# Four PSUM banks for folded keys and values in a windowed attention kernel

### What is the reference?

```python
xn = group_norm(x, groups=32)
xw = windows_of_8x8(roll(xn, -4, -4))
xd = max_pool_2x2(xw)
q, k, v = xw @ Wq + bq, xd @ Wk + bk, xd @ Wv + bv
s = (q * 32 ** -0.5) @ k.T + relative_bias
p = softmax(where(shift_mask, -inf, s))
y = x + roll(unwindow((p @ v) @ Wo + bo), 4, 4)
```

### What was edited?

PSUM is 4,096 float32 columns wide, in eight banks of 512. The area for folded keys and values grows from three banks to four (columns 2048 to 4095). The heads are taken four and then two at a time instead of three and three, and the two waits of TensorE for its own matmuls (`p_row`) are gone. ScalarE moves the folded keys in two instructions, since they no longer lie side by side. The bank for this comes from the transposed probabilities, which now share bank 0 with the B part of the output: a transposition waits for the addition of the block two before, and the B part of `attend` waits for the low probabilities of the block after the one in hand. So the high and low probabilities are made one step earlier. The orders of ScalarE and VectorE change: the two parts of the folded values are taken apart, the exponentials stand between them on ScalarE, the totals and the reciprocal between them on VectorE, and VectorE's subtraction for keys and values (`low_keys_values`) comes last in the step.

```diff
--- before.py
+++ after.py
@@ -57,18 +57,35 @@
+P_T = 0
+P_N = P_T
 P_O = 256
 P_S = 1024
-P_T = 1536
-P_N = P_T
-P_K = 2048
-P_X = 2560
+P_K = 1536
+P_X = 2048
+BANK = 512
 PX = 256
-KEY_TRIPLES, KEY_SLOTS = ((2, 0, 1), (4, 5, 3)), (0, 4, 1, 5, 2, 3)
-VALUE_TRIPLES, VALUE_SLOTS = ((0, 2, 3), (4, 5, 1)), (0, 1, 2, 4, 3, 5)
+TURNS = ((0, 1, 2, 3), (4, 5))
+KEY_SLOTS = (0, 4, 1, 5, 2, 3)
+def key_columns(h):
+    slot = KEY_SLOTS.index(h)
+    return P_X + PX * (slot + slot // 4)
+VALUE_SLOTS = (2, 4, 3, 5, 0, 1)
+def value_columns(h):
+    return P_X + BANK * h if h < 4 else P_X + BANK * (h - 2) + PX
 def head_rows(h, base):
@@ -166,8 +183,14 @@
         v_half, v_pool = sem("v_half"), sem("v_pool")
         v_kv, v_fv, v_max, v_sum, v_inv, v_p, v_y = (
             sem(n) for n in ("v_kv", "v_fv", "v_max", "v_sum", "v_inv", "v_p", "v_y"))
-        p_kv, p_fk, p_fv, p_row, p_s, p_sub, p_t, p_av = (
-            sem(n) for n in ("p_kv", "p_fk", "p_fv", "p_row", "p_s", "p_sub", "p_t", "p_av"))
+        p_kv, p_fk, p_fv, p_s, p_sub, p_t, p_av = (
+            sem(n) for n in ("p_kv", "p_fk", "p_fv", "p_s", "p_sub", "p_t", "p_av"))
+        def folded_value_views():
+            late = acc(P_X + 2 * BANK, 2 * BANK).rearrange("p (s c) -> p s c", c=PX)
+            early = acc(P_X, 2 * BANK).rearrange("p (s c) -> p s c", c=BANK)
+            return (slice(0, 4), late[:, :, 0:C]), (slice(4, 6), early[:, :, 0:C])
         block = ctx.enter_context(nc.Block())
...
@@ -413,12 +435,11 @@
                 nc.vector.scalar_tensor_tensor(kv16[n % 2][:, 1], acc(P_K, KV), 1.0 / UP, kv16[n % 2][:, 0],
                                                ALU.mult, ALU.subtract).then_inc(v_kv, 1)
-            def low_folded_values(n):
+            def low_folded_values(n, part):
+                dve.wait_ge(a_fv, 2 * n + part + 1)
                 t = folded_v[n % 2]
-                for part, heads in enumerate((slice(0, 4), slice(4, 6))):
-                    dve.wait_ge(a_fv, 2 * n + part + 1)
-                    view = acc(P_X, HEADS * PX).rearrange("p (h c) -> p h c", c=PX)[:, heads, 0:C]
-                    nc.vector.tensor_tensor(t[:, heads, 1], view, t[:, heads, 0], ALU.subtract).then_inc(v_fv, 1)
+                heads, view = folded_value_views()[part]
+                nc.vector.tensor_tensor(t[:, heads, 1], view, t[:, heads, 0], ALU.subtract).then_inc(v_fv, 1)
             def pool_keys(n):
@@ -468,17 +489,19 @@
                     add_input(j - 3)
                 if inside(j):
                     maxima(j)
-                if inside(j - 2):
-                    low_probs(j - 2)
                 if inside(j + 4):
                     pool_keys(j + 4)
+                if inside(j - 1):
+                    low_probs(j - 1)
+                if inside(j + 1):
+                    low_folded_values(j + 1, 0)
                 if inside(j):
                     totals(j)
                     invert_totals(j)
+                if inside(j + 1):
+                    low_folded_values(j + 1, 1)
                 if inside(j + 2):
                     low_keys_values(j + 2)
-                if inside(j + 1):
-                    low_folded_values(j + 1)
         @block.scalar
         def _(act):
@@ -517,18 +540,19 @@
                 act.wait_ge(p_fk, n + 1)
                 if n >= 2:
                     act.wait_ge(p_s, n - 1)
-                nc.scalar.activation(folded_k[n % 2][:].rearrange("p h s (w n) -> p (h s) w n", n=NK),
-                                     acc(P_X, HEADS * PX).rearrange("p (s n w) -> p s w n", n=NK, w=WB),
-                                     ACT.Copy).then_inc(a_fk, 1)
-            def high_folded_values(n):
-                act.wait_ge(p_fv, n + 1)
-                if n >= 2:
-                    act.wait_ge(s_vw[(n - 2) % 3], 16 * HEADS * ((n - 2) // 3 + 1))
-                t = folded_v[n % 2]
-                for heads in (slice(0, 4), slice(4, 6)):
-                    view = acc(P_X, HEADS * PX).rearrange("p (h c) -> p h c", c=PX)[:, heads, 0:C]
-                    nc.scalar.activation(t[:, heads, 0], view, ACT.Copy).then_inc(a_fv, 1)
+                for slots, at in ((slice(0, 4), P_X), (slice(4, 6), P_X + 5 * PX)):
+                    view = acc(at, PX * (slots.stop - slots.start))
+                    last = nc.scalar.activation(folded_k[n % 2][:, slots].rearrange("p h s (w n) -> p (h s) w n", n=NK),
+                                                view.rearrange("p (s n w) -> p s w n", n=NK, w=WB), ACT.Copy)
+                last.then_inc(a_fk, 1)
+            def high_folded_values(n, part):
+                if part == 0:
+                    act.wait_ge(p_fv, n + 1)
+                    if n >= 2:
+                        act.wait_ge(s_vw[(n - 2) % 3], 16 * HEADS * ((n - 2) // 3 + 1))
+                heads, view = folded_value_views()[part]
+                nc.scalar.activation(folded_v[n % 2][:, heads, 0], view, ACT.Copy).then_inc(a_fv, 1)
             def exps(n):
                 act.wait_ge(p_sub, n + 1)
@@ -544,18 +568,20 @@
                 nc.scalar.activation(ph[n % 2][:], acc(P_T, TOK, slice(0, HK)), ACT.Copy).then_inc(a_p, 1)
             for j in range(-3, STEPS + 2):
-                if inside(j - 2):
-                    high_probs(j - 2)
                 if inside(j + 3):
                     high_keys(j + 3)
                 if inside(j + 1):
                     move_folded_keys(j + 1)
+                if inside(j - 1):
+                    high_probs(j - 1)
+                if inside(j + 1):
+                    high_folded_values(j + 1, 0)
                 if inside(j):
                     exps(j)
+                if inside(j + 1):
+                    high_folded_values(j + 1, 1)
                 if inside(j + 2):
                     high_keys_values(j + 2)
-                if inside(j + 1):
-                    high_folded_values(j + 1)
         @block.tensor
         def _(pe):
@@ -596,19 +622,15 @@
                 pe.wait_ge(v_kv, n + 1)
                 if n:
                     pe.wait_ge(v_fv, 2 * n)
-                for turn, triple in enumerate(KEY_TRIPLES):
+                for turn in TURNS:
                     for part in range(2):
                         for step, (sw, sk) in enumerate(terms):
-                            for h in triple:
+                            for h in turn:
                                 rows = head_rows(h, 0)
                                 slot, at = (0, 0) if h < 4 else (2, 256)
-                                if turn == 1 and h == KEY_TRIPLES[1][-1] and part == step == 0:
-                                    pe.wait_ge(p_row, 2 * n + 1)
-                                last = mm(acc(P_X + PX * KEY_SLOTS.index(h) + 128 * part, KEYS),
+                                last = mm(acc(key_columns(h) + 128 * part, KEYS),
                                           wq16[rows, slot + sw, 128 * part:128 * part + 128],
                                           kv[rows, sk, at:at + KEYS], start=step == 0, stop=step == 2)
-                                if h == KEY_TRIPLES[0][0] and part == 1 and step == 2:
-                                    last.then_inc(p_row, 1)
                 last.then_inc(p_fk, 1)
             def fold_values(n):
@@ -618,21 +640,16 @@
                 pe.wait_ge(a_fk, n + 1)
                 if n == 0:
                     pe.wait_ge(s_bias, 16 * 8)
-                for turn, triple in enumerate(VALUE_TRIPLES):
-                    for step in range(4):
-                        for h in triple:
+                for turn in TURNS:
+                    for h in turn:
+                        rows = head_rows(h, CB)
+                        mm(acc(value_columns(h), C), ones_pairs[rows], out_bias[rows], start=True)
+                    for step, (sw, sk) in enumerate(terms):
+                        for h in turn:
                             rows = head_rows(h, CB)
-                            o = acc(P_X + PX * VALUE_SLOTS.index(h), C)
-                            if step == 0:
-                                if turn == 1 and h == VALUE_TRIPLES[1][-1]:
-                                    pe.wait_ge(p_row, 2 * n + 2)
-                                mm(o, ones_pairs[rows], out_bias[rows], start=True)
-                                continue
-                            sw, sk = terms[step - 1]
                             slot, at = (0, 128) if h < 4 else (2, 256)
-                            last = mm(o, kv[rows, sk, at:at + KEYS], wo16[rows, slot + sw], stop=step == 3)
-                            if h == VALUE_TRIPLES[0][0] and step == 3:
-                                last.then_inc(p_row, 1)
+                            last = mm(acc(value_columns(h), C), kv[rows, sk, at:at + KEYS], wo16[rows, slot + sw],
+                                      stop=step == 2)
                 last.then_inc(p_fv, 1)
             def score_bias(n):
@@ -664,8 +681,8 @@
             def transpose_probs(n):
```

(9 more changed lines are left out.)

### Where does the old version spend its time?

One profiled execution on the slowest core, in us unless ns is written; L12 is line 12 of the kernel. 1 busy time (PEld: TensorE's weight loads), 2 busy tenths in 40 slices (PEclk: granted clock), 3 DMA queues, 4 the chain that ended last, 5 costly groups with the idle time before them and its releaser, 6 DMA issues.

```text
span 642.6 us, 25016 instructions; the slowest of 8 cores (626.0 to 642.6 us)
## 1 busy us (share of the span) xinstructions
PE 441.9 (69%) x10476; PEld 356.8 (56%) x10476; DVE 492.3 (77%) x862; ACT 276.2 (43%) x514; POOL 315.0 (49%) x618
## 2 busy tenths in 40 slices
PE   0000000000468998998999999989999999989994
PEld 0000000000256886876888878878788877768874
DVE  2679987778736886885888888878888878848764
ACT  0000000000037664664666656656666566546651
POOL 6000000000277775765676776766767767655610
PEclk9999999999969999997999999999999999979996
DMA  8999999999107787886798887797777979786664
GB/s 241 324 348 343 334 342 341 345 338 339 50 1 160 197 199 183 214 207 162 189 219 217 213 221 193 205 224 182 208 211 201 227 195 212 169 205 154 174 160 138
DMA packets 81875, 141.04 MB, mean 219 GB/s; under 512 B 9570, under 2 KB 58980, under 8 KB 75620
## 3 DMA queue, kind: packets, MB, share of 16 engines
q1 hardware_dynamic: 80640, 138.45, 77.6%
q10 hardware_dynamic: 1124, 1.01, 0.6%
HBM read 76.50 MB, written 25.17 MB: 158 GB/s over the span
## 4 chain that ended last, share of the span: by engine, by line
PE 66%; DMA 18%; DVE 9%; issue 3%; POOL 1%; ACT 1%; SPq 1%; DVEq 0%; POOLq 0%
PE ps L565 62%; DMA stat_x<-stat_source 18%; DVE stats L387 5%; PE ps L670 4%; DVE part L391 1%; DVE folded_v L421 1%; SPq L200 1%; DVE x_buf L463 1%; ACT folded_v L531 1%; ACT folded_k L520 0%; POOL z_b L269 0%; DVE pl L457 0%; POOL pooled_b L269 0%; POOL z_a L269 0%; POOL pooled_a L269 0%
## 5 line engine op out<-in xcount | busy, mean ns | idle before, releaser
L520 ACT ACTIVATE folded_k<-ps 128x1536 f32<-128x1536 f32 x64 | 92.9, 1452 | 135.9 <-PE ps L565 135.9
L387 DVE BATCH_NORM_STATS2 stats<-stat_x 128x6 f32<-128x512 f32 x192 | 117.3, 676 | 33.8 <-DMA stat_x<-stat_source 33.6
L421 DVE TENSOR_TENSOR folded_v<-ps,folded_v 128x768 f16<-128x768 f32 (+1 forms) x128 | 91.0, 752 | 26.1 <-ACT folded_v L531 26.1
L507 ACT ACTIVATE kh_a<-pooled_a 128x128 f16<-128x128 f32 x64 | 19.9, 311 | 172.7 <-POOL pooled_b L269 172.7
L565 PE MATMUL ps<-ph,vw 96*128 96x64 f16 (+1 forms) x2048 | 90.5, 198 | 2.8 <-DVE pl L457 1.7
L531 ACT ACTIVATE folded_v<-ps 128x768 f16<-128x768 f32 (+1 forms) x128 | 76.3, 648 | 32.6 <-PE ps L565 32.6
L565 PEld LDWEIGHTS ps<-ph,vw 96*128 96x128 f16 (+1 forms) x2048 | 75.8, 106 | 25.0 <-issue 23.0
L565 PE MATMUL ps<-pl,vw 96*128 96x64 f16 (+1 forms) x1024 | 84.7, 196 | 0.0
L565 PE MATMUL ps<-part,same_group 128*128 128x1 f32 x2 | 0.6, 362 | 119.9 <-DVE part L391 119.9
L269 POOL TENSOR_SCALAR pooled_a<-pooled,rstd,shift 128x128 f32<-128x128 f32 x64 | 29.0, 453 | 107.1 <-DVE pooled L433 107.1
L313 POOL TENSOR_TENSOR rstd<-spread,power 128x2 f32<-128x2 f32 x1 | 0.7, 720 | 155.8 <-DVE spread L403 155.8
(11 more groups left out here) (104 smaller groups left out, 1110.6 us busy)
## 6 DMA issues: line engine op xcount, KB each, us to landing
stat_x<-stat_source SPq DMA_DIRECT2D x48, 1024.0 KB, 22.0
vw<-folded_v SPq DMA_DIRECT2D x384, 96.0 KB, 3.6
x_buf<-x SPq DMA_DIRECT2D x64, 384.0 KB, 6.1
y<-x_buf SPq DMA_DIRECT2D x64, 384.0 KB, 4.3
wkv<-Wkv ACTq DMA_DIRECT2D x1, 384.0 KB, 13.0
wq<-Wqt ACTq DMA_DIRECT2D x1, 256.0 KB, 16.5
wo<-Wo ACTq DMA_DIRECT2D x1, 192.0 KB, 8.1
out_bias<-out_bias_hl ACTq DMA_DIRECT2D x8, 0.4 KB, 6.5
```

The lines of the kernel that those rows point to most:

```text
L387: last = nc.vector.bn_stats(stats[:, i * (CHUNK // BN) + b, :], stat_x[k][:, BN * b:BN * b + BN])
L421: nc.vector.tensor_tensor(t[:, heads, 1], view, t[:, heads, 0], ALU.subtract).then_inc(v_fv, 1)
L507: nc.scalar.activation(kh_a[k][:], pooled_a[k][:], ACT.Copy)
L520: nc.scalar.activation(folded_k[n % 2][:].rearrange("p h s (w n) -> p (h s) w n", n=NK), acc(P_X, HEADS * PX).rearrange("p (s n w) -> p s ...
```

### What were the times without the change?

| | |
|---|---|
| time, median of 3 runs | 646.77 us (640.69 to 647.31) |
| time of the profiled execution | 644.49 us |
| its span, slowest core | 642.6 us |
| spans of the 8 cores | 626.0 to 642.6 us |
| granted TensorE clock, by core | 0.972 to 0.983 |
| TensorE busy | 441.9 us, 69% of the span |
| VectorE busy | 492.3 us, 77% |
| ScalarE busy | 276.2 us, 43% |
| GpSimd busy | 315.0 us, 49% |
| TensorE's share of the chain that ended last | 66% |
| start of TensorE's next folded values after the key move of 405.15, by the timeline | 406.75 us |
| one reciprocal of VectorE (L453), mean in 300 to 600 us | 0.303 us |
| one exponential of ScalarE (L537), mean there | 0.485 us |
| one copy of the high probabilities, ScalarE (L544), mean there | 0.593 us |
| one subtraction of the low probabilities, VectorE (L457), mean there | 0.677 us |

### What was predicted before the run?

TensorE set the 6.55 us step; the change would make the loop through three engines the limit at 7.07 us. Taking 0.50 us more a step, 64 x 0.50 = 32 us, 646.8 + 32 = 679 us, between 657 and 694 us.

### Faster or slower?

Slower: a run takes 2.7% more time than it did.

The changed kernel takes 658.47 us (median of 4 runs, 655.96 to 661.23), beside 647.04 us for the kernel before (4 runs, 640.69 to 649.17). The ratio is 1.0268, with a 95% interval of 1.0218 to 1.0319: slower, by about 17 us. The ratio compares fast runs alone, so it is not the quotient of the two medians, which lie 11.4 us apart. The profiled execution took 660.83 us, and its slowest core spans 658.9 us.

The account below looks back on a forecast made before the run.

Parts of the forecast that it names:

- 0.50 us of spare time: Before the change, the next folded keys start 0.50 us later than the end of VectorE's subtraction would allow.
- The loop: From folded keys over ScalarE and VectorE back to folded keys: 6.55 - 0.50 - 0.35 + 0.07 + 1.2 + 0.1 = 7.07 us.
- The addition on VectorE: Totals 0.55, reciprocal 0.30, keys and values 0.50 us now follow the first folded-value subtraction; less overlap, 1.2 us.
- ScalarE's move of the folded keys in two instructions: On ScalarE, in the loop: the move as two instructions costs about 0.07 us more.
- The two removed waits of TensorE for itself: On TensorE: 0.18 us each, 0.35 us off the loop, at most 22 us off the kernel.
- TensorE's own path over the exponentials: TensorE's score bias waits for exponentials, now behind a folded-value copy on ScalarE: about 6.9 us a step.
- the multiplication by 64: Over all 64 steps, 0.50 us more each: 64 x 0.50 = 32 us added to 646.8 us.
- The other side: VectorE and ScalarE queues hide moved work; TensorE keeps most of 22 us: 628 us; faster by over 1%, chance 0.10.
- Four matmuls and then two, side by side: On TensorE: the 60 small matmuls, now four and two side by side, priced at nothing.

### Why was the prediction right in its direction and too high in its size?

The forecast was 679 us, between 657 and 694; the changed kernel took 658.5 us, 1.5 us inside the range.

**The main cause.** The change put VectorE's totals and reciprocal between the two parts of the folded-value subtraction and its keys-and-values subtraction last. The next folded keys need all of these, so the loop from the folded keys over ScalarE and VectorE back to them grew by more than its 0.50 us of spare time. The quiet step, the time between two steps' same instruction where nothing disturbs it, went from 6.50 to 6.95 us. Two runs show it: that VectorE order alone, put into the kernel before with its old banks, took 678.0 us beside 644.7 us (a step of 7.31 us); and the changed kernel with VectorE's totals behind the keys and values and ScalarE's exponentials ahead of the folded-value copies took 644.6 us, level with the kernel before. Right behind lies a second cause, ScalarE's order. With VectorE's order alone put right the changed kernel took 653.5 us and 6.80 us a step, held by the exponentials that stand behind a folded-value copy; with ScalarE's alone put right it took 656.9 us and still 6.95 us a step. Of the 0.45 us a step, VectorE's order alone gives back 0.15 and the two together 0.43.

**What held, step by step.**

- The loop was said to become 7.07 us long. It is 6.95 us in the changed kernel's trace, which is the step: from the folded keys to ScalarE's move 0.88, the move 1.51, to the folded values 0.15, to ScalarE's copy 0.88, to VectorE's subtraction 0.84, VectorE's part 2.64, to the next folded keys 0.05.
- The addition on VectorE was put at 1.2 us. VectorE's part was 1.42 us before and is 2.64 us now, 1.22 us more.
- ScalarE's move of the folded keys in two instructions was to cost 0.07 us more. It takes 1.51 us in place of 1.45.
- The two removed waits of TensorE for itself were put at 0.35 us a step. The two stretches that held them, from the folded keys to ScalarE's move and from the folded values to its copy, went from 1.10 and 1.09 us to 0.88 us each, 0.43 us together. The Trainium skill, TensorEngine Tiling (Array Packing), section Gotcha 1: PSUM Pressure, says that row tiles must write to different PSUM banks, so that tiling by rows asks for more PSUM. The kernel keeps to that with waits of its own, which the traces show: with three banks the loader stood 15.2 us over 86 waits at the second turn, 0.18 us each, with four it does not. What two row tiles in one bank would do, no run here shows.
- TensorE's own path over the exponentials was said to take about 6.9 us. With VectorE's order put right alone, this path held the kernel, at 6.80 us a step.

**What failed: the multiplication by 64.** The prediction priced every step at the difference of two quiet ones, 0.50 us, and added 64 x 0.50 = 32 us to 646.8 us. The quiet steps differ by 0.45 us, 28.3 us over 63 of them, which takes off 3.7 us. The larger miss is that a part of the kernel before is not quiet: its cores lost 18.0 us of 427.5 beyond 63 quiet steps, the changed kernel's lost 9.3 us. That takes off 8.7 us more and leaves 19.6 us between the cores' mean distances. Between the timed runs, where the slowest core counts, it is 17 us (1.0268). The last 5.5 us of the miss lie in the base: 658.5 us over 1.0268 is 641.3 us, and the sum started at 646.8.

Where the irregular part sits can be counted. From 190 to 600 us, pauses of TensorE's weight loader of 0.45 us or more that no other engine's work explains added up to 13.9 us a core before and 6.2 us after. From 205 to 600 us, where 8 cores have 82 and 53 of them, the steps that hold one lie 14.2 us a core above quiet steps before and 5.8 us after. That is 8.4 us of difference, nearly all of the 8.7. TensorE's granted clock explains little of the difference: from 190 to 600 us it was at the half level, 1.2 GHz, for 9.2 us a core before and 7.3 us after, and the two cores of the kernel before whose clock never fell there still had irregular parts of about 12 and 9 us, with pauses of 12.0 and 8.4 us.

Why a pause costs less in a kernel with spare time on TensorE, one run shows plainly. In the kernel before with VectorE's new order alone, TensorE waits 0.89 us a step for VectorE (35.7 us over 40 waits). Its 12 pauses from 205 to 600 us, of 0.46 to 1.01 us and 8.6 us in all, made their steps 0.9 us longer in all: the wait behind a pause shrinks by as much. In the changed kernel TensorE waits 0.60 and 0.26 us in a step, and the pauses still to be seen cost what they last (43.8 us in all, their steps 46 us longer). How many of the others fell into its waits, and how many never arose at the slower pace, no run tells.

**What the pauses are.** The page counts 83 packets of 1.36 MB on the queue of instructions in both kernels, which is 16 KB each and more than one a step. The packets' times in the traces tie the pauses to them: from 205 to 600 us, over six kernels and all cores, 398 of the 415 pauses end 1.2 to 1.8 us after such a packet has landed (79 of 82 in the kernel before, 51 of 53 in the changed one), while the stretches of that kind make up 11% of the time. So late instructions are the likely cause; no run altered their supply, so it is a tie in time and not a test. The Trainium skill, Runtime: NRT & Kernel Launch, section Instruction fetch mechanics, says that a sequencer fetches its instructions in blocks of 16 KiB and that crossing into the next is mostly hidden. The size agrees with the packets. Most of them pass unseen here too, some 75 in that stretch of the kernel before against 10 pauses a core.

**The other side** was that the queues would hide the moved work and the kernel would take 628 us. They hid none of it: VectorE runs its queue in the written order, and the totals' 0.54 us stand between the two subtractions in the changed kernel's timeline. Even with the two orders put right, the banks' 0.43 us did not show. That kernel took 644.6 us, with a quiet step of 6.52 us. In its timeline VectorE's maxima, now behind the totals, make TensorE wait 0.34 us in 27 of 44 steps, which is the likely reason; no run took that wait away.

### What carries over to other kernels?

Where one engine sets the pace and the next loop has half a microsecond to spare, an exchange in the queue of an engine that is not the bottleneck costs time as soon as it puts more than that between two ends of the loop: add up, start to start, what stands between the arrival that opens the loop and the last result that closes it. The longest wait in a profile is not the one that limits: here a wait of 0.60 us a step could be removed without gain, while the one of 0.26 us lay in the loop that set the step. Behind the loop that limits stands the next, here 0.15 us shorter, and it caps what mending the first can give. And price a change with the mean step as well as with the quiet one: a kernel whose pacing engine has no spare time pays for every disturbance, and one with spare time gets part of it back.

### What did the runs show that was not expected?

- A wait of TensorE's weight loader is longer than what it costs. In the changed kernel the loader stood 0.28 us before the folded keys, but between the last score matmuls and the first folded-key matmuls there were only 0.10 us, and with VectorE's order put right, which removed the wait, the step was 0.15 us shorter.
- The same instruction took longer in other company. VectorE's first step of the pooling took 0.55 us in the changed kernel, where GpSimd was idle beside it (406.47 to 407.02, GpSimd's next instruction at 407.66), and 0.74 us with both orders altered (from 489.24), where GpSimd's low keys ran beside it (489.14 to 489.57); the means from 300 to 600 us are 550 and 724 ns. The cause was not tested.
- Four matmuls and then two, side by side, took no longer than three and three: the 36 of the folded keys span 0.84 us, against 1.07 us with the wait of 0.17 us among them.
